# Extra products on the tensor engine in the idle times of a decoder layer

## The edit

A function `keep_busy(n, bank)` is added on PE. It issues n products of the weights `WKA` (128x128) with `WQA` (128x512), both f32, into a bank that no other instruction reads before it is written again. It is called in `attention1` of rows 0 to 2 (26 products a row), in `attention1` of rows 3 to 7 (15 a row), in row 0's steps between and after (22 and 17), and twice in the drain (36 and 10): 238 in all. It waits for nothing and signals nothing.

```diff
+DRAIN_GAPS = 36, 10
+STEADY_SCORES = {(0, 3): 2, (1, 3): 1}
+TAIL_GAP, ROUTE_GAP, SPREAD_GAP = 5, 6, 1
+FIRST_SCORES = {(1, 3): 3, (2, 3): 3, (3, 3): 3, (2, 5): 2, (3, 5): 2}
+FIRST_GAPS = {"x3": 1, "x5": 1, "x6": 1, "x7": 1, "nat": 2, "ctxT": 3, "p1": 11, "p2": 2}
+CONTEXT_GAPS = {3: 4, 4: 4, 5: 1, 6: 1, 7: 1, 8: 1, 9: 4, 10: 1}
...
+            def keep_busy(n, bank):
+
+                for _ in range(n):
+                    pe.matmul(bank, WKA[:], WQA[:], start=True, stop=True)
...
                         if g >= 2 and n in NAT_AT:
                             rows_of_heads(b, g - 2, NAT_AT[n])
+                        if b >= 3:
+                            keep_busy(STEADY_SCORES.get((g, n), 0), S[0])
+                        else:
+                            keep_busy(FIRST_SCORES.get((g, n), 0), S[0])
                         scores(GZ * g + n)
...
                         for n in range(AHEAD):
                             ahead(g, n)
+                        if b < 3 and g == 0:
+                            keep_busy(8, S[0])
                         if b >= 3 and g == 0:
+                            keep_busy(TAIL_GAP, S[0])
                             tail(b - 3, 5)
                             tail(b - 3, 7)
+                            keep_busy(ROUTE_GAP, S[0])
                             route(b - 3, 0)
                             route(b - 3, 2)
                         if b >= 3 and g == 1:
+                            keep_busy(SPREAD_GAP, S[0])
                             spread_inputs(b - 3)
...
+                if b < 3:
+                    keep_busy(5, S[0])
                 for t in range(TH):
                     rows_of_heads(b, NH // 4 - 2, t)
...
                 for n, step in enumerate(BETWEEN if i else FIRST):
+                    if i == 0:
+                        keep_busy(FIRST_GAPS.get(step, 0), S[0])
...
                     if p in C_AT:
+                        if i == 0:
+                            keep_busy(CONTEXT_GAPS[C_AT[p]], S[0])
                         project_context(i, C_AT[p])
...
+            keep_busy(DRAIN_GAPS[0], Z[0])
             softmax2_alone(B - 2)
             pass_maxima(B - 1)
             experts(B - 3)
+            keep_busy(DRAIN_GAPS[1], Z[0])
             softmax2_alone(B - 1)
```

## The program it belongs to

```python
# x: (8, 256, 128), ctx: (8, 1601, 128)
x = layernorm(x + attn(x))          # 64 heads of 8, causal
#   w = softplus(q k / |k|); w = w * sigmoid(1.81 * w); w = 0 where w < sink
#   out = (w @ v + sink * v_null) / (sum(w) + sink + 1e-6); 4 projections, mean
x = layernorm(x + xattn(x, ctx))    # 16 query heads on 8 key heads
#   ternary weights, rounded activations; softmax over 1601 keys
x = layernorm(x + ffn(x))           # one shared expert, 8 routed ones
#   silu(x @ wg.T) * (x @ wu.T) @ wd.T, the routed expert by argmax
```

## Where the time went without the edit

| what | value |
|---|---|
| time, median of 3 | 1749.6 us (1745.33 to 1765.74) |
| the profiled execution's time | 1763.08 us |
| its span | 1760.5 us |
| PE busy | 1321.9 us (75%) |
| PE weight loads | 585.5 us (33%) |
| DVE busy | 1225.3 us (70%) |
| ACT busy | 972.7 us (55%) |
| POOL busy | 490.0 us (28%) |
| granted PE clock, mean | 0.832 |

### Profiler output for the unedited kernel

One profiled execution on the slowest core, in us unless ns is written; L12 is line 12 of the kernel. 1 busy time (PEld: TensorE's weight loads), 2 busy tenths in 40 slices (PEclk: granted clock), 3 DMA queues, 4 the chain that ended last, 5 costly groups with the idle time before them and its releaser, 6 DMA issues. The chain is left out here.

```text
span 1760.5 us, 23659 instructions
## 1 busy us (share of the span) xinstructions
PE 1321.9 (75%) x8861; PEld 585.5 (33%) x8861; DVE 1225.3 (70%) x2230; ACT 972.7 (55%) x1505; POOL 490.0 (28%) x574
## 2 busy tenths in 40 slices
PE   3275566667886988698868988798869882787878
PEld 1023223123223632354215522462235320116157
DVE  4284377957878788788779887977888782673133
ACT  0370660084677557764677467746776672472831
POOL 6143443151414231431324231414043101000000
PEclk9966566555996899689887999698969996698999
DMA  5101200220112001200120011101120001000000
GB/s 167 57 1 39 90 12 6 80 57 1 36 49 58 1 9 76 61 1 8 63 61 15 1 55 50 41 1 34 50 59 1 9 11 39 1 1 5 1 1 7
DMA packets 35410, 57.85 MB, mean 33 GB/s; under 512 B 2984, under 2 KB 27056, under 8 KB 33376
## 3 DMA queue, kind: packets, MB, share of 16 engines
q1 hardware_dynamic: 35296, 56.35, 9.9%
HBM read 42.78 MB, written 13.57 MB: 32 GB/s over the span
## 5 line engine op out<-in xcount | busy, mean ns | idle before, releaser
L752 ACT ACTIVATE PRB<-SS 128x512 f32<-128x512 f32 (+1 forms) x728 | 398.6, 596 | 218.2 <-PE SS L1146 217.7
L1588 DVE TENSOR_REDUCE PRB<-ZP 128x2 f32<-128x802 f32 x296 | 292.4, 988 | 100.9 <-PE ZP L1130 100.4
L1504 DVE SCALAR_TENSOR_TENSOR PRB<-PRB,SINKS 128x320 f32<-128x320 f32 x512 | 291.5, 636 | 86.0 <-ACT PRB L693 85.7
L1146 PE MATMUL SS<-QS,KS 64*128 64x512 bf16 x780 | 238.7, 403 | 91.5 <-ACT PRB L752 51.4
L550 POOL TENSOR_SCALAR_AFFINE_SELECT PRB<-PRB 64x512 f32<-64x512 f32 x256 | 188.7, 737 | 217.8 <-ACT PRB L678 202.3
L1588 DVE TENSOR_REDUCE PRB<-ZMA 128x2 f32<-128x802 f32 x216 | 213.4, 988 | 47.0 <-PE ZMA L1130 46.4
L1159 PE MATMUL ZMA<-PRB,V 128*9 128x512 f32 (+1 forms) x1664 | 230.9, 632 | 0.7 <-ACT PRB L744 0.6
L928 PE MATMUL ZP<-QS,KS 64*64 64x256 bf16 (+1 forms) x592 | 114.3, 378 | 69.7 <-ACT PRB L678 42.7
L678 ACT ACTIVATE PRB<-ZP 128x512 f32<-128x512 f32 x216 | 122.8, 607 | 67.0 <-PE ZP L928 66.1
L693 ACT ACTIVATE PRB<-PRB 128x1280 f32<-128x1280 f32 x128 | 154.3, 1260 | 3.3 <-POOL PRB L550 3.0
L1146 PEld LDWEIGHTS SS<-QS,KS 64*128 64x128 f16 x780 | 61.1, 96 | 266.3 <-ACT PRB L752 196.5
(11 more groups left out here) (240 smaller groups left out, 1836.3 us busy)
## 6 DMA issues: line engine op xcount, KB each, us to landing
QS<-q_scr SPq DMA_DIRECT2D x32, 384.0 KB
CIN<-in_ctx_t SPq DMA_DIRECT2D x8, 768.0 KB
q_scr<-PRB SPq DMA_DIRECT2D x8, 768.0 KB, 3.5
KS<-k_scr SPq DMA_DIRECT2D x16, 312.0 KB
k_scr<-KT SPq DMA_DIRECT2D x8, 416.0 KB, 2.5
KS<-k_scr SPq DMA_DIRECT2D x16, 208.0 KB
KS<-k_scr SPq DMA_DIRECT2D x32, 96.0 KB
KS<-k_scr SPq DMA_DIRECT2D x16, 104.0 KB
```

Source lines behind the costliest of these rows:

```text
L752: act.activation(PR2[0:n, u % 8, :], S[u % 2][0:n, :], ACT.Exp).then_inc(sem["sexp"], 1)
L1146: pe.matmul(bank[0:n, :], KS2[half(kv % 2), b % 2, kv // 2, n4 * P:n4 * P + n], QS2[half(kv % 2), b % 2, kv // 2, :, :].rearrange("p g t - ...
L1504: ins = dve.scalar_tensor_tensor(out=v, in0=v, scalar=SINKS[:, NH * br + h:NH * br + h + 1], in1=v, op0=ALU.is_ge, op1=ALU.mult)
L1588: dve.tensor_reduce(out=MPAIR.rearrange("p t (r x) c -> p t r x c", r=2)[:, t, :, 2 * n + g, c], in_=bank2[:, :, 0:MCOLS], axis=AX.X, op=A ...
```

## Timing with the edit

The edit cost 1.7% of the run time.

The kernel became slower: 1780.8 us against 1747.46 us, a ratio of 1.0171 with a 95% interval of 1.0128 to 1.0215.

The account below looks back on a forecast made before the run. It took PE's waits and half-speed clock as the limit, with rows 0 to 2 bound partly by other engines. Gains of 13 us (drain), 20 (rows 3 to 7) and 17 (rows 0 to 2, chain) sum to 50: 1700 us, range 1660 to 1742.

Parts of the forecast that it names:

- The drain's cost: Before row 6's second softmax, 36 products lasting about 31 us against 25.57 us of waiting would cost 5 us.
- The drain's gain: After the drain's products, the roughly 35 us at half pace would shrink by about 18, net 13 us.
- Rows 3 to 7: PE-bound slices would give back some 5 us each, less 1 us of products that overrun: 20 us.
- Rows 0 to 2 and row 0's chain: These parts, bound partly by other engines, would gain another 17 us.
- the strongest way to the other side: Products begin at half clock, last 1.9 us, overrun gaps, delay the scores and row 0's chain; time about 1775 us.

## Afterwards

### Why the prediction was wrong

The prediction said about 50 us faster, as the sum of three terms: the drain 13, rows 3 to 7 20, rows 0 to 2 with row 0's chain 17. The kernel became 33 us slower (1780.8 against 1747.46 us).

The main cause is the 36 products in front of the second softmax of row 6. In PE's program they stand behind the wait for row 7's stacked queries and keys, which landed after 23.84 us of idling, while the first score had come after 25.57 us of it; so they begin when PE's wait is all but over, and for 33.19 us nothing but PE works. Without them the kernel took 1753.75 us in place of 1780.8, 27 us less; with them alone it took 1786.17 us, with 1748.04 us for the kernel before beside it.

- **The drain's cost (predicted: about 31 us of products against 25.57 us of waiting, so 5 us).** This is the step that failed most. The length was right (33.19 us measured), but the products were laid over the gap without a look at which wait stands ahead of them in program order. The idle row names the transfer that ended the gap last; another wait, ahead of the products, was nearly as late. What could overlap was 25.57 - 23.84 = 1.7 us, and the measured cost is 31.6 us from PE's last transpose to the first score.
- **The drain's gain (predicted: 35 us at half pace shrink by 18).** The half clock was taken for the limit of a round that lasted 5.92 us, because a round took 2.86 us at full clock elsewhere. But the two rounds are not the same. The fast one had two maxima, the slow one three; and fast rounds have two bank pairs in turn for their maxima (ZP and ZMA in the first rows below, from a fast round of three maxima, 3.02 us), while the slow one has only ZP, which PE and DVE hand to each other. With 30 products moved into the idle time, so that PE came to the stage at full clock, the time was 1748.78 us against 1748.04 us before: the clock did not hold (0.69 and 0.78 in the stage's first two 11 us), and the round still took 5.35 us. The hand-over alone, every 1.44 us at full clock, lets a round of three maxima fall to some 4.3 us at best (an estimate), not to 2.86. The idle brackets of 0.66 and 0.67 us for DVE in the half-clock rows (the last below) were the sign.
- **Rows 3 to 7 (predicted 20 us: five rows that give back some 5 us each, less 1 us of overrun).** The mechanism was right and the size off. These products alone made the kernel 9.2 us faster (1740.46 against 1749.61 us; 8 to 17 us by the interval of the ratio). The PE-bound slice of row 4 went from a clock of 0.52 (0.63 and 0.71 in two kernels without products there) to 1.00, and its eight down records from 2.07 to 1.16 us. Rows 5 to 7 came out much as forecast, an overrun of about 1 us and some 4.5 us given back. Row 3 did not: there five products took 7.24 us in a gap of 3.36 us, the clock fell to half all the same, and the row lost 3.7 us and gained nothing.
- **Rows 0 to 2 and row 0's chain (predicted 17 us of gain).** The sign was wrong: alone they cost 14.1 us (1763.66 against 1749.61 us; 8 to 16 us by the interval). Eleven products last 11 us where PE had idled 7.13 us, in each of the three rows, and that makes some 10 us of it. The prediction had seen PE idle 13.8 of 44 us but never laid the products beside one gap. The loss through overruns stood in it as the strongest way to the other side, with 1775 us. It is a part of the slowing, and not the largest.

Two stretches of the kernel before, on the drain's gain: three maxima of the fast round from 700.50 to 703.52 us beside row 2's maxima, and two of the slow round from 1499.97 to 1505.89 us in the drain.

```profile
701.48 0.34 PE L1130 MATMUL ZP<-KS,QS 64*128 64x401 f16 x2
...
701.87 0.33 PE L1130 MATMUL ZMA<-KS,QS 64*128 64x401 f16 x2
...
702.92 0.36 PE L1130 MATMUL ZP<-KS,QS 64*128 64x401 f16 x2
```

```profile
1503.41 0.52 PE L1130 MATMUL ZP<-KS,QS 64*128 64x401 f16 x2 [0.66 <-DVE PRB L1588]
...
1505.02 0.52 PE L1130 MATMUL ZP<-KS,QS 64*128 64x401 f16 x2 [0.67 <-DVE PRB L1588]
```

The parts of rows 3 to 7 and of rows 0 to 2 largely cancel: without the 36 products the kernel is level with the one before (ratio 1.0014, 0.9993 to 1.0036).

The Trainium skill, "TensorE: Matmul & The Clock Gate", section "HAM oscillation — how this bites in real kernels", says that a long enough wait for a transfer puts PE back to half clock and that the next piece of work begins cold. The traces agree: after 25.35 us of waiting PE came back at 0.61 us for two score records, and at 0.39 us when products had filled the wait. The same page, section "Loop structure matters more than you think", marks DVE's copy out of PSUM (the banks that PE writes) as something that does not break PE's warmth in a loop whose next matmuls follow immediately. In the stage here they cannot follow before DVE has emptied the bank pair, and PE did not stay warm: after 26 us of products without a pause the clock averaged 0.69 in the stage's first 11 us, with pauses for DVE of up to 2.74 us.

### What to carry to other kernels

A product that only keeps PE busy is free only if it starts when the gap starts and ends before the gap ends. So look at every wait that stands ahead of it in program order, and lay its measured time (here 0.87 to 1.45 us each) beside the gap's own row. A half clock in a stage is no price by itself: first ask whether PE's products or a hand-over between PE and another engine sets the pace, and compare only rounds that do the same work through the same number of banks. A shift between two traces also carries what their two executions differ in by chance, so a part's worth comes from running that part alone.

### What the runs showed of the hardware

- A 128x512 product in f32, two records, took 0.868 us in a row of 26 or 30 that followed busy work (granted clock 1.00), and 0.92 us on average in the row of 36 that began after 23.84 us of idling.
- The granted clock fell from 1.00 to 0.63 and then 0.50 (three 11 us windows in a row) inside a stage that PE had entered at full clock after 33 us of products without a pause, while PE waited up to 3.13 us for DVE in between.
- Of two executions with the same instructions up to that point, one had a half-clock stretch where the other had next to none (0.55 and 0.91 in about the same 11 us of work).
